# Running the projections of a token tile inside the next tile's feed-forward

### What is the reference?

```python
def bitnet_linear(x, weight, scale_param):
    s = jnp.maximum(jnp.mean(jnp.abs(weight), axis=1), 1e-08)
    binary_w = jnp.sign(weight / s[:, None])
    y = jnp.einsum('bsi,oi->bso', x, binary_w)
    y = y * (s * scale_param)[None, None, :]
    return jnp.nan_to_num(y, nan=0.0, posinf=1000000.0, neginf=-1000000.0)
# feed-forward: W1, W3 are 1376 x 512, W2 is 512 x 1376
h = jax.nn.silu(x @ W1.T) * (x @ W3.T)
ffn = h @ W2.T
# attention: 32 heads of 16, 8 key-value heads
q, k, v = (bitnet_linear(x, w, s) for w, s in ((q_weight, q_scale), (k_weight, k_scale), (v_weight, v_scale)))
attn = jax.nn.softmax(einsum('bhqd,bhkd->bhqk', q, k) / sqrt(16))
o = bitnet_linear(attn @ v, o_weight, o_scale)
# the block
x = x + 0.5 * ffn(layernorm(x));  x = x + o(layernorm(x));  x = x + 0.5 * ffn(layernorm(x))
```

### What does the change do?

The blocks of the first feed-forward and of the projections become one. In the feed-forward of tile t, chunk by chunk, tile t-1 is normalised (chunks 0 and 1, from the output rows that are still in SBUF), turned (after chunks 1 and 2) and projected, one unit after each of the chunks 3 to 8, with the unit's passes on the other engines in the chunk that follows. The last tile is projected after the last feed-forward tile. Of the eight PSUM banks one holds the gate, one the value (two each before), four the output, and two are shared by turns and projections. The buffers of a unit are single; before, they were two or three. The mask now goes into the buffer `rest` rather than `neg`. The signs of the output weight are prepared first, stored to HBM and loaded again when the output projection begins.

```diff
-        ffn(nc, sem, "ffn1", W, io["x"], io["x1"], hand_on=True)
-        projections(nc, sem, W, io["x1"], io["qparts"], io["kparts"], io["vaug"])
+        ffn_project(nc, sem, W, io["x"], io["x1"], io["qparts"], io["kparts"], io["vaug"])
 # ffn_project, buffers
+        up_bank, y_bank, x_bank = [pb(f"up{w}") for w in range(2)], [pb(f"y{s}") for s in range(SUB)], [pb(f"x{i}") for i in range(2)]
+        raw, fin, neg, rest = (sb(n, [P, TT], F32) for n in ("raw", "fin", "neg", "rest"))
+        parts = sb("parts", [P, 3, TT], BF16)
+        Z_TURN, UNIT_AT = 1, 3
 # SyncE
+            def residual(t):
+                if not isinstance(t, int) or t > 0:
+                    sp.wait_ge(z_turned, SUB * t)
+                sp.dma_start(xres[:, :, :], tile(src, t)).then_inc(xres_ready, 16)
+            with sp.Fori(0, NT - 2) as z:
+                residual(z + 1)
+                load_in(z + 2)
+                store_parts(z)
+                store(z + 1)
 # VectorE
+            def signs(z, u):
...
+                nc.vector.tensor_scalar(fin[:, :], raw[:, :], 0.0, FIN_LIMIT, ALU.max, ALU.min)
+                nc.vector.tensor_scalar(neg[:, :], raw[:, :], 0.0, -FIN_LIMIT, ALU.min, ALU.max).then_inc(signs_ready, 1)
+                dve.wait_ge(part3_done, NQK * z + u + FREE)
+                nc.vector.tensor_scalar(rest[:, :].bitcast(I32), raw[:, :], 0.0, 0.0, ALU.mult, ALU.is_equal).then_inc(mask_ready, 1)
+            def keep_finite(z, u):
+                dve.wait_ge(pool_cleaned, UNITS * z + u + 1)
+                dve.wait_ge(mask_ready, UNITS * z + u + 1)
...
+                nc.vector.copy_predicated(fin[:, :], rest[:, :].bitcast(I32), raw[:, :]).then_inc(cleaned, 1)
+            def main(t, z, has_next):
+                for m in range(HC):
+                    u = m - UNIT_AT - 1
+                    if z is not None:
+                        if m == 0:
+                            z_stats(z, stats_before)
+                        if m == 1:
+                            z_normalise(z)
+                        if m in (Z_TURN + 1, Z_TURN + 2):
+                            for s in range(2):
+                                zT_low(z, 2 * (m - Z_TURN - 1) + s)
+                        if 0 <= u < UNITS:
+                            signs(z, u)
+                            keep_finite(z, u)
+                    hidden(t, m)
+                    if z is not None and 0 <= u < V:
+                        take_rest(z, u)
+                    hidden_low(t, m)
+                    if has_next and m == 2:
+                        stats_of(t + 1, 0 if z is None else stats_before + SUB)
 # ScalarE, per chunk: scale(z, u), silu(t, m), first_part(z, u), hidden_high(t, m), second_part(z, u)
 # TensorE
+            def up(t, m):
...
+                for w in range(2):
+                    if w == 0 and (not isinstance(t, int) or c0 > 0):
+                        pe.wait_ge(a_read, c0)
+                    if w == 1:
+                        pe.wait_ge(b_read, c0 + FREE)
...
+                up(t, 0)
+                for m in range(1, HC):
+                    up(t, m)
+                    if m == HC - 1:
+                        break
+                    down(t, m - 1)
+                    if z is not None:
+                        if m in (Z_TURN, Z_TURN + 1):
+                            for s in range(2):
+                                z_turn(z, 2 * (m - Z_TURN) + s)
+                        if UNIT_AT <= m < UNIT_AT + UNITS:
+                            project(z, m - UNIT_AT)
...
+            main(LAST, LAST - 1, False)
+            for s in range(SUB):
+                z_turn(LAST, s)
+            for u in range(UNITS):
+                project(LAST, u)
 # weight_prep, SyncE, in the loop over the sign units
+                if u == NS - 1:
+                    sp.wait_ge(sign_out, DC)
+                    sp.dma_start(io["o_scratch"], o_sign.rearrange("p k d -> p (k d)").bitcast(F32)).then_inc(o_stored, 16)
 # output_projection: SyncE's first transfer, and TensorE's wait ahead of the first matmul
+            sp.dma_start(o_sign.rearrange("p k d -> p (k d)").bitcast(F32), o_scratch).then_inc(o_ready, 16)
+            pe.wait_ge(o_ready, 16)
```

More of the change, by code:

```diff
@@ L648, in mask_finite, with ffn_project @@
     nc.vector.tensor_scalar(mask, raw, 0.0, 0.0, ALU.mult, ALU.is_equal).then_inc(mask_ready, 1)
-def projections(nc, sem, W, src, qparts, kparts, vaug):
+def ffn_project(nc, sem, W, src, dst, qparts, kparts, vaug):
     with ExitStack() as c:
[L656 to L668, removed]
+        sb = lambda n, s, d: c.enter_context(nc.sbuf_tensor(f"f1_{n}", s, d))
+        S = lambda n: sem(f"f1_{n}")
+        pb = lambda n: c.enter_context(nc.psum_tensor(f"f1_{n}", [P, TT], F32))
+        up_bank, y_bank, x_bank = [pb(f"up{w}") for w in range(2)], [pb(f"y{s}") for s in range(SUB)], [pb(f"x{i}") for i in range(2)]
+        xin, xres = W["xin"], sb("xres", [P, SUB, D], F32)
+        xT_hi, xT_lo = sb("xT_hi", [P, DC, TT], F32R), sb("xT_lo", [P, DC, TT], F32R)
+        sil, h = sb("sil", [P, TT], F32), sb("h", [P, TT], F32)
+        h_hi = [sb(f"h_hi{i}", [P, TT], F32R) for i in range(2)]
+        h_lo = [sb(f"h_lo{i}", [P, TT], F32R) for i in range(2)]
@@ L682, in projections @@
         UNITS = NQK + 1
[L683 to L686, removed]
+        Z_TURN, UNIT_AT = 1, 3
+        LAST = NT - 1
+        rows = lambda m: P if m < HC - 1 else HTAIL
+        tile = lambda ap, t: (ap[bass.ds(t * TT, TT), :] if not isinstance(t, int) else ap[t * TT:(t + 1) * TT, :]
+                              ).rearrange("(s p) d -> p s d", p=P)
         block = c.enter_context(nc.Block())
@@ L702, in main, with load_in, store, store_parts @@
+            def load_in(t):
+                sp.wait_ge(turned, SUB * t)
+                sp.dma_start(xin[:, :, :], tile(src, t)).then_inc(xin_ready, 16)
+            def store(t):
+                sp.wait_ge(y_done, SUB * (t + 1) + FREE)
+                sp.dma_start(tile(dst, t), xres[:, :, :]).then_inc(out_stored, 16)
+            def store_parts(z):
+                b, half = z // 2, z % 2
                 cols = bass.ds(half * TT, TT)
                 for u in range(NQK):
-                    sp.wait_ge(part3_done, NQK * t + u + 1 + FREE)
@@ L715, in _ @@
[L715 to L721, removed]
-            sp.wait_ge(v_stored, 16 * NT + FREE)
[L724 to L729, removed]
@@ L734, in projections @@
-        behind = lambda t, step, by, has_prev: shifted(t, step, -by, UNITS, has_prev, False)
+                    sp.wait_ge(part3_done, NQK * z + u + 1 + FREE)
+                    to, row = (qparts, b * D + u * P) if u < DC else (kparts, b * KVD)
+                    sp.dma_start(to[:, bass.ds(row, P), cols].rearrange("a r t -> r a t"), parts[:, :, :]).then_inc(parts_stored, 16)
+                sp.wait_ge(v_placed, z + 1 + FREE)
+                to = vaug.rearrange("(b k) h p s c -> b h p k (s c)", b=BATCH)
@@ new lines, in store_parts @@
+                sp.dma_start(to[bass.ds(b, 1), bass.ds(half, 1)].rearrange("a o p k n -> (a o p) k n"),
+                             vt.rearrange("p k s c -> p k (s c)")).then_inc(v_stored, 16)
+            sp.sem_inc(parts_stored, FREE)
+            sp.sem_inc(v_stored, FREE)
+            residual(0)
+            load_in(1)
+            store(0)
+            with sp.Fori(0, NT - 2) as z:
[3 more added lines that the diff above has]
+                store(z + 1)
@@ L736, in _ @@
+            residual(LAST)
+            store_parts(LAST - 1)
+            store(LAST)
+            store_parts(LAST)
+            sp.wait_ge(out_stored, 16 * NT)
+            sp.wait_ge(parts_stored, 16 * NQK * NT + FREE)
+            sp.wait_ge(v_stored, 16 * NT + FREE)
         @block.gpsimd
@@ L739, in _, with z_rstd, rstd_of @@
             nc.gpsimd.memset(vt[:, :, :, :], 1.0).then_inc(ones_set, 1)
-            def rstd_of(t):
-                chain.enter((t - 1) * RSTD_LINKS)
+            def z_rstd(z, before):
+                chain.enter(before)
+                pool.wait_ge(z_stats_ready, z + 1)
+                pool.sem_inc(chain.apart, 1)
+                rstd_on_pool(nc, chain, mv, ve, rstd, tmp, W["neg_half"], z_rstd_ready)
+            def rstd_of(t, before):
+                chain.enter(before)
                 pool.wait_ge(stats_ready, t)
-                pool.wait_ge(xn_ready, t - 1 + FREE)
@@ L768, in _, with add_signs, third_part @@
[L768 to L771, removed]
+            def add_signs(z, u):
+                pool.wait_ge(signs_ready, UNITS * z + u + 1)
+                nc.gpsimd.tensor_tensor(fin[:, :], fin[:, :], neg[:, :], ALU.add).then_inc(pool_cleaned, 1)
+            def third_part(z, u):
+                pool.wait_ge(part2_done, NQK * z + u + 1)
+                nc.gpsimd.tensor_tensor(parts[:, 2, :], rest[:, :], parts[:, 1, :], ALU.subtract).then_inc(part3_done, 1)
@@ new lines, in units @@
+            def units(z):
+                for u in range(UNITS):
```

(238 more changed lines are left out.)

203 lines of the change are left out of this document (69 added, 134 removed).

### What did one profiled run look like?

One profiled execution on the slowest core, in us unless ns is written; L12 is line 12 of the kernel. 1 busy time (PEld: TensorE's weight loads), 2 busy tenths in 40 slices (PEclk: granted clock), 3 DMA queues, 4 the chain that ended last, 5 costly groups with the idle time before them and its releaser, 6 DMA issues. The chain is left out here.

```text
span 1880.0 us, 26687 instructions
## 1 busy us (share of the span) xinstructions
PE 1680.1 (89%) x8268; PEld 944.5 (50%) x8268; DVE 1087.9 (58%) x1439; ACT 804.5 (43%) x1445; POOL 179.0 (10%) x184
## 2 busy tenths in 40 slices
PE   4499999999643699999999999999996499999998
PEld 3388888887321023333333333333325388888886
DVE  8622323231798688888888888888837722222211
ACT  5511111111333067777777777777781011111111
POOL 6000000000456100000000000000005500000000
PEclk9699999999766599999999999999998799999999
DMA  4200101010232201111111111111014500101010
GB/s 132 74 18 1 67 0 67 0 67 8 85 103 89 65 10 31 30 30 30 30 30 30 30 30 30 30 30 30 22 29 144 175 1 0 67 1 66 4 41 23
DMA packets 86527, 82.26 MB, mean 44 GB/s; under 512 B 32017, under 2 KB 62929, under 8 KB 86353
## 3 DMA queue, kind: packets, MB, share of 16 engines
q1 hardware_dynamic: 86480, 81.67, 14.1%
HBM read 54.50 MB, written 26.74 MB: 43 GB/s over the span
## 5 line engine op out<-in xcount | busy, mean ns | idle before, releaser
L1098 DVE TENSOR_REDUCE at_negmax<-at_max 128x1 f32<-128x1024 f32 x512 | 608.3, 1215 | 133.8 <-PE at_max L1215 126.8
L1180 ACT ACTIVATE at_prob<-at_s 128x512 f32<-128x512 f32 x990 | 538.3, 596 | 190.7 <-PE at_s L1245 190.7
L522 DVE TENSOR_TENSOR ffn_h<-ffn_sil,ffn_up 128x512 f32<-128x512 f32 (+1 forms) x88 | 60.6, 688 | 484.8 <-ACT ffn_sil L558 484.8
L1215 PE MATMUL at_max<-at_kst,at_qst 96*128 96x512 bf16 x1024 | 276.2, 391 | 40.9 <-DMA at_qst<-qparts 33.6
L1245 PE MATMUL at_s<-at_qst,at_kst 128*128 128x512 bf16 x990 | 308.3, 386 | 1.7 <-ACT at_prob L1180 1.6
L589 PE MATMUL ffn_up<-ffn_xT_hi,up_hi 128*128 128x512 f32 (+1 forms) x704 | 278.2, 395 | 2.8 <-DVE ffn_xT_lo L512 2.8
L589 PE MATMUL ffn_up<-ffn_xT_lo,up_hi 128*128 128x512 f32 (+1 forms) x704 | 278.3, 395 | 0.0
L589 PE MATMUL ffn_up<-ffn_xT_hi,up_lo 128*128 128x512 f32 (+1 forms) x704 | 277.4, 394 | 0.0
L1255 PE MATMUL at_o<-at_prob,at_vst 128*32 128x512 f32 x2048 | 273.6, 606 | 3.5 <-ACT at_prob L1180 0.6
L558 ACT ACTIVATE ffn_sil<-ffn_up 128x512 f32<-128x512 f32 (+1 forms) x88 | 52.7, 598 | 493.7 <-PE ffn_up L589 493.6
L1245 PEld LDWEIGHTS at_s<-at_qst,at_kst 128*128 128x128 bf16 x990 | 77.0, 97 | 309.8 <-ACT at_prob L1180 279.7
(11 more groups left out here) (138 smaller groups left out, 1350.5 us busy)
## 6 DMA issues: line engine op xcount, KB each, us to landing
at_qst<-qparts SPq DMA_DIRECT2D x192, 64.0 KB, 2.2
xin<-x SPq DMA_DIRECT2D x8, 1024.0 KB, 6.8
qparts<-qkv_parts SPq DMA_DIRECT2D x16, 384.0 KB, 2.5
xin<-in_x SPq DMA_DIRECT2D x4, 1024.0 KB, 7.4
ffn_xres<-in_x SPq DMA_DIRECT2D x4, 1024.0 KB, 5.3
attn_out<-at_out SPq DMA_DIRECT2D x16, 256.0 KB, 2.6
op_res<-x SPq DMA_DIRECT2D x16, 256.0 KB, 2.8
x<-op_res SPq DMA_DIRECT2D x16, 256.0 KB, 2.0
```

Of the source, the lines that this page charges most:

```text
L522: nc.vector.tensor_tensor(h[0:n], sil[0:n], up_bank[m % 2][1][0:n, :], ALU.mult).then_inc(b_read, 1)
L1098: nc.vector.tensor_reduce(negmax[half][:, col:col + 1], max_bank[j % 2][:, :], AX.X, ALU.max, negate=True).then_inc(max_read, 1)
L1180: nc.scalar.activation(prob[n % 2][:, h, :], bank_of(s, wide), ACT.Exp).then_inc(exp_done, 1)
L1215: last = nc.tensor.matmul(max_bank[j % 2][:, half * TT:(half + 1) * TT], qst[i][0:SROWS, t // SUB, h, t % SUB * P:(t % SUB + 1) * P], kst[ ...
```

### What were the times without the change?

| what | us |
|---|---|
| median of 3 runs | 1879.22 |
| lowest and highest | 1878.89, 1881.86 |
| span of the profiled execution | 1880.0 |
| TensorE matmul busy | 1680.1 (89%) |
| VectorE busy | 1087.9 (58%) |
| ScalarE busy | 804.5 (43%) |
| GpSimd busy | 179.0 (10%) |

### What happened to the run time?

New time over old: 0.9841, so faster.

The kernel took 1851.14 us in the median of four runs (1848.80 to 1851.42), against 1879.06 us in four runs of the kernel before: a ratio of 0.9841, with a 95% interval of 0.9827 to 0.9855, or 28 us less.

The account below looks back on a forecast made before the run. The prediction took TensorE to limit the first feed-forward and VectorE the projections. Its terms, -147 + 35 + 65 + 11 + 6 = -30 us, gave 1849 us, between 1834 and 1866 us.

Parts of the forecast that it names:

- TensorE's moved work takes about 35 us: In the first feed-forward: three of four tiles' projection matmuls and transposes add about 35 us to TensorE's stream at full clock.
- The vector work of a unit fits beside a chunk, and one bank each for gate and value holds nothing: In shared chunks: unit's vector work fits beside TensorE's 10 us; single banks cost nothing, product taken about 7 us early.
- The next tile's input load, queued behind the turn of the projected tile, makes the first projection wait about 4 us in two tiles, 11 us with the lower clock behind it: In the feed-forward: late input load and statistics delay the first projection about 4 us in two tiles; 11 us with lower clock.
- The last tile is left exposed for 65 us: Behind the feed-forward: the last tile's serial chain, five units near 6.9 us each plus lead-in, values and closing, 65 us.
- Reload and store of the output signs cost 4.5 and 1.5 us: Reloading signs at the output projection's start costs about 4.5 us, storing them in the preparation 1.5 us.
- The strongest rival: Passes ahead of the gate-value product delay TensorE about 4 us in 18 shared chunks: 72 us more, about 1921 us; slower: 0.05.

### Why was the prediction right, and where its steps were off?

The forecast was 1849 us (1834 to 1866), and 1851.1 us was measured. The main cause of the gain is the overlap. Before, the projections of four tiles ran behind the feed-forward for 147 us, in which VectorE was busy for 121 us and TensorE for 67. Now three of the four tiles run beside a feed-forward in which VectorE had worked 97 of 380 us, and only the last tile is left behind it, for 59 us. With the overlap alone taken away, and the fused block, the rows kept in SBUF and the shorter passes left in, the kernel took 1957.0 us, 106 us more than with it and 75 us more than before. So the gain does not come from fusing the blocks as such with single buffers; what the fusion would bring with two buffers for a unit was not tried.

The stage behind the feed-forward became 88 us shorter, and the kernel only 28 us. The rest was paid inside the feed-forward, which became 51 us longer: TensorE, which bounds the feed-forward, has to do the moved matmuls and turns, and other costs come with them. Point by point:

- *TensorE's moved work takes about 35 us*: about right. By the distances between matmuls it took 36.9 us at full clock, and with the input load issued ahead, where TensorE no longer waits in it, the stretch from the first gate matmul to the end of the last feed-forward matmul is 412.1 us against 374.6 us before, 37.4 us more. That each matmul in this stream costs its distance was shown directly: on top of that order of transfers, without the low half's products in the three tiles (15.6 us by their distances; the projections are then less exact), the stretch became 15.3 us shorter and the kernel took 1819.5 us instead of 1838.3.
- *The vector work of a unit fits beside a chunk, and one bank each for gate and value holds nothing*: right. In the whole feed-forward TensorE waited on other engines for 2.0 us at its start and for 8.3 us in the two waits of the next point, and never for the gate's or the value's bank.
- *The next tile's input load, queued behind the turn of the projected tile, makes the first projection wait about 4 us in two tiles, 11 us with the lower clock behind it*: the waits were 4.3 and 4.0 us, the matmuls at the lower clock 5.1 us more, 13.4 us in all. With the load issued ahead in SyncE's queue the kernel took 1838.3 us, 13 us less. So nearly a third of what the change gives with the better order of two transfers was lost to the order that it had.
- *The last tile is left exposed for 65 us*: it was 59.3 us, the step that was missed most. A unit's chain came every 6.2 us and not every 6.9 us, since the store of the single parts buffer had nearly always landed when the buffer was wanted; the five units took 30.4 us instead of 34.5. The way up to the first scaling took 19.7 us where 21.5 had been put, the values and the closing 9.2 where 8.5 had been put.
- *Reload and store of the output signs cost 4.5 and 1.5 us*: the output projection became 4.7 us longer in the trace, 2.7 us of it the wait for the signs; kernels with the same reload show 3.6 to 7.3 us. The store in the preparation cost nothing that the trace shows, as the first turn starts at 87.7 us in both; the first gate matmul comes 0.9 us later, of which 0.6 us is a turn's wait for VectorE to take a low half out of one of the two banks that the turns now share.
- Not in the sum: in the traces the unchanged second feed-forward was 2.0 us shorter. Its first 3 us ran at a granted clock of 0.51 before and 1.00 in the changed kernel's trace. With the load issued ahead it began at 0.50 again, so this is no property of the change.

The closeness of the total, 2 us, is in part luck. Between the traces the exposed tile came 5.7 us cheaper than forecast and the second feed-forward 2.0 us; the moved matmuls came 1.9 us dearer, the late load 2.4 us, with small items to both sides. That is 33 us less against the 30 forecast, and the medians, which are what was forecast, show 28.

The strongest rival, that the passes ahead of the gate-value product set the pace of the shared chunks and make the kernel slower, falls by two of these observations: after the start TensorE never waits ahead of a gate or value matmul, and where its own work is 15.6 us shorter, with the same work on the other engines, the stretch shortens by 15.3 us.

How much of the remaining 59 us two buffers for a unit would save was not tried.

### What carries over to other kernels?

Work that is bound by one engine is cheap inside a stage that is bound by another, but it is not free: price it by what it adds to the stream of the engine that bounds that stage (here 37 us, for three quarters of a stage of 147), and keep the part that can't be overlapped, the last tile, as a serial chain in the sum. Then follow each queue of transfers through the new order: a load that has long been allowed to start, but is queued behind a wait that the change put there, cost 13 us here, and two exchanged lines gave it back. In such a fusion each engine's order also matters at the seam: in the kernel without the overlap the next tile's silu stood behind all passes of a tile, and TensorE waited 7.0 to 8.4 us for it.

### What did the runs show of the hardware that was not expected?

VectorE's and GpSimd's passes held each other up. Before, the mask was made after the addition of the unit ahead, while GpSimd added the next one (timelines, the kernel before and then the changed one; L648 and L836 are the same pass):

```profile
597.52 1.64 POOL L759 TENSOR_TENSOR qkv_fin<-qkv_fin,qkv_neg 128x512 f32<-128x512 f32 x1 [1.56 <-DVE qkv_neg L643]
597.96 1.49 DVE L648 TENSOR_SCALAR qkv_neg<-qkv_raw 128x512 int32<-128x512 f32 x1
```

```profile
546.75 0.41 DVE L836 TENSOR_SCALAR f_rest<-f_raw 128x512 int32<-128x512 f32 x1
546.91 1.38 POOL L762 TENSOR_TENSOR f_fin<-f_fin,f_neg 128x512 f32<-128x512 f32 x1 [0.69 <-DVE f_neg L834]
```

The mask that starts 0.44 us into the addition takes 1.49 us and ends 0.3 us behind it; the one that starts 0.16 us ahead of the addition takes 0.41 us. Of the 24 masks before, 16 go like the first line. In three others, with the same 0.44 us, the mask took 0.42 us and the addition 1.99 us, so there GpSimd was the one held, and the order of the starts in the trace does not tell which of the two it is. The predicated copy goes the same way: before, 19 of 24 took 1.44 to 1.59 us, all begun during a large GpSimd pass, and now all 24 take 0.73 to 0.76 us. The Trainium skill says in "SBUF — State Buffer", section "Who interferes with whom", that VectorE and GpSimd share a pair of SBUF ports under an exclusive lock, and that a VectorE instruction in a two-port mode contends with GpSimd for it: the one that issues first has the pair for its whole length, and the other is blocked. The trace agrees in that one of the two passes is held, the mask by 1.07 us or the addition by 0.6 us; that the mask runs in such a mode no trace shows. What the mask's new place alone would bring in the two blocks of before was not tried.

A change from float16 to float32 matmuls cost next to nothing, though a distance read alone seems to say otherwise. In the kernel with the load issued first, TensorE's timeline at the end of a projection at full clock:

```profile
222.40 0.38 PE L1014 MATMUL f_x<-f_zT_hi,qkv_sign 128*128 128x512 f16 x1
222.62 0.38 PE L1014 MATMUL f_x<-f_zT_lo,qkv_sign 128*128 128x512 f16 x1
222.65 0.58 PE L1036 MATMUL f_up<-f_xT_hi,up_hi 128*128 128x512 f32 x1
223.07 0.39 PE L1036 MATMUL f_up<-f_xT_lo,up_hi 128*128 128x512 f32 x1
223.29 0.40 PE L1036 MATMUL f_up<-f_xT_hi,up_lo 128*128 128x512 f32 x1
```

The first gate matmul is 0.42 us ahead of the second, where the later ones are 0.22 to 0.24 us apart, which looks like 0.2 us lost. But it starts 0.03 us behind the last float16 matmul, where those are 0.22 us apart. The two distances together are 0.45 us, and so are a regular float16 and a regular float32 distance. So the 3.7 us of longer distances in the table belong for the most part to the projections. Behind the values' matmuls of 128 columns, 0.056 us apart, the same sum comes to 0.05 us over the regular distances, in three places.
